# Loading fixed patterns and first operands inside the norm stage, and the first loads in order of use

**Profile.** The page is one execution under the profiler, slowest core; times in us unless marked ns, Lnnn a source line. Parts: engine busy times, 40 slices in busy tenths (PEclk is TensorE's granted clock), DMA queues, the critical chain, the costliest instruction groups (busy, mean ns, idle before and its releaser), DMA issues.

```text
span 590.7 us, 19030 instructions
## 1 busy us (share of the span) xinstructions
PE 517.6 (88%) x6378; PEld 385.9 (65%) x6378; DVE 428.5 (73%) x1190; ACT 351.0 (59%) x792; POOL 300.8 (51%) x302
## 2 busy tenths in 40 slices
PE   3999996489989999999999999999999997987740
PEld 2554543367767777777777777777777765966530
DVE  3688886899969999998988889889898642222110
ACT  3677774236666766767667676676676684332200
POOL 6598886400006663362362352467777730665562
PEclk9999999569999999999999999999999999999985
DMA  5477775913524336245245245265362343878945
GB/s 182 140 220 211 234 220 142 251 50 81 128 68 82 93 94 165 71 112 162 72 113 158 61 121 157 63 148 132 106 162 63 103 119 96 182 153 190 243 71 155
DMA packets 108636, 79.35 MB, mean 134 GB/s; under 512 B 16173, under 2 KB 103423, under 8 KB 108400
## 3 DMA queue, kind: packets, MB, share of 16 engines
q1 hardware_dynamic: 99888, 74.46, 46.1%
q0 software_dynamic: 8704, 4.32, 5.3%
HBM read 50.71 MB, written 30.08 MB: 137 GB/s over the span
## 4 chain that ended last, share of the span: by engine, by line
PE 54%; DMA 14%; POOL 11%; issue 11%; DVE 3%; SPq 3%; ACT 1%; POOLq 1%; DVEq 0%; ACTq 0%
PE PS L673 14%; DMA sum_rows<-xn,meta_i 10%; PE PS L567 9%; PE PS L612 8%; PE PS L609 6%; POOL shared L1107 5%; PE PS L624 4%; PE PS L569 3%; POOL parts L1110 3%; PE PS L655 2%; PE PS L644 2%; PE PS L621 2%; DVE mx L1009 2%; POOL slot_rows L1170 2%; PE PS L650 1%
## 5 line engine op out<-in xcount | busy, mean ns | idle before, releaser
L1009 DVE TENSOR_REDUCE mx<-PS 128x4 f32<-128x1024 f32 (+7 forms) x256 | 186.1, 751 | 34.1 <-PE PS L569 32.0
L775 ACT ACTIVATE shared<-PS 128x1024 f32<-128x1024 f32 x128 | 131.0, 1023 | 51.3 <-PE PS L612 47.4
L1170 POOL DMA_INDIRECT slot_rows<-stage x128 | 126.8, 990 | 41.2 <-issue 39.1
L567 PE MATMUL PS<-kr,qbd 96*128 96x224 f16 (+6 forms) x896 | 109.1, 222 | 15.1 <-DVE qbd L895 8.5
L673 PE MATMUL PS<-shared,vp 128*32 128x256 f32 (+1 forms) x2048 | 109.8, 332 | 0.2 <-ACT shared L781 0.2
L569 PE MATMUL PS<-kr,qbd 128*128 128x32 f16 x1024 | 107.2, 182 | 0.0
L781 ACT ACTIVATE shared<-PS 128x512 f32<-128x512 f32 x128 | 76.2, 596 | 51.4 <-DVE PS L1002 47.1
L1117 POOL TENSOR_TENSOR shared<-shared,b_all 128x512 f32<-128x512 f32 x16 | 20.6, 1286 | 158.5 <-DMA shared<-x 158.4
L567 PEld LDWEIGHTS PS<-kr,qbd 96*128 96x128 f16 x896 | 80.6, 100 | 18.9 <-DVE qbd L895 8.7
L569 PEld LDWEIGHTS PS<-kr,qbd 128*128 128x128 f16 x1024 | 82.7, 98 | 1.3
L673 PEld LDWEIGHTS PS<-shared,vp 128*32 128x32 f32 x2048 | 53.7, 109 | 38.2 <-issue 8.2
(11 more groups left out here) (106 smaller groups left out, 766.5 us busy)
## 6 DMA issues: line engine op xcount, KB each, us to landing
qk_parts<-parts SPq DMA_DIRECT2D x16, 512.0 KB, 3.3
qb<-qk_parts SPq DMA_DIRECT2D x48, 128.0 KB
kr<-qk_parts SPq DMA_DIRECT2D x48, 128.0 KB
qm<-qk_parts SPq DMA_DIRECT2D x48, 128.0 KB
kp<-qk_parts SPq DMA_DIRECT2D x192, 32.0 KB
stage<-xd SPq DMA_DIRECT2D x16, 268.0 KB
x_in<-x SPq DMA_DIRECT2D x16, 256.0 KB, 3.2
xd<-xn SPq DMA_DIRECT2D x16, 256.0 KB, 3.3
```

The costliest lines, as they stand in the source:

```text
L567: nc.tensor.matmul(view[:, g, 0:CH * i], qbd[b_][0:KR_ROWS, g, i].rearrange("p h q -> p (h q)"), kr[v][0:KR_ROWS, g, b_ * T:b_ * T + CH * ...
L775: nc.scalar.activation(p0[q].rearrange("p h t -> p (h t)"), bank(0, 2), ACT.Exp, scale=SCALE).then_inc(p0_exp, 1)
L1009: nc.vector.reduce_max(mx[:, b_, :, i], view[:, :, 0:CH * (i + 1)], AX).then_inc(mx_done, 1)
L1170: nc.gpsimd.indirect_dma_start(slot_dram, bass.IndirectOffsetOnAxis(ap=stage[v][:].bitcast(I32)[:, t, ROW + c:ROW + c + 1], axis=0), stage ...
```

**Old kernel.**

| what | value |
|---|---|
| time, median of 3 runs | 592.88 us (591.96 to 595.85) |
| span of the profiled execution | 590.7 us |
| TensorE busy (matmul) | 517.6 us, 88% |
| VectorE / ScalarE / GpSimd busy | 428.5 / 351.0 / 300.8 us |
| TensorE busy, 20 to 80 us (three stretches of 20 us) | 18.9, 18.5, 18.9 us |
| TensorE busy, 100 to 110 us; granted clock | 1.47 us; 0.57 |
| granted clock, 110 to 120, 120 to 130, 130 to 140 us | 0.50, 0.57, 1.00 |
| DMA engines' mean busy share, 60 to 80 us | 0.75 (226 GB/s) |
| x load of a pair: 256 KB, issue to landing | 3.2 us (median) |
| VectorE's spread of one head (qbd, line 895) | 526 ns mean of 128 |

**Reference program.**

```python
xn = _layernorm(x, axis=-1)
x = x + _L0_attn_ref(xn, ...) + _L0_ffn_ref(xn, ...)
# attention, per batch and head
q = q * rope + _rotate(q) * (1.0 - rope)        # k likewise
att = jnp.einsum('bhtd,bhsd->bhts', q, k) * (1.0 / math.sqrt(DH))
att = softmax(where(causal, att, -inf))
y = einsum('bhts,bhsd->bhtd', att, v) @ Wproj.T + bproj
```

**Patch.** The identity matrix becomes the first column block of the packed constants and is loaded by itself; epsilon leaves the packed constants and is written by a memset on VectorE. SyncE issues x of pair 0, the identity, x of pair 1, the weights of v and router, those of q and k, then the rest of the constants; six further loads (biases, output weights, masks) follow step 2. The twelve pattern loads move from behind step 14 to behind step 4. The operands of pair 0's maxima are loaded behind step 13, those of pair 1's behind step 14, and pair 0's main operands behind step 15 (before: behind steps 15, 16 and 17). TensorE waits for each weight load on its own semaphore.

```diff
--- before.py
+++ after.py
@@ -80,16 +80,15 @@
     sign = np.where(np.arange(P) % 2 == 0, -1.0, 1.0).astype(np.float32)[:, None]
     rows = np.arange(P)
     f = {}
+    f["ident"] = np.eye(P, dtype=np.float32)
     f["rope"] = rt
     f["rope1"] = (np.float32(1.0) - rt) * sign
-    f["ident"] = np.eye(P, dtype=np.float32)
     f["order"] = np.tile(8.0 - np.arange(NE), (P, TILES))
     f["grp"] = np.tile(np.arange(TILES) // (TILES // NGRP) * CAP, (P, 1))
     f["tok"] = rows[:, None] + P * np.arange(TILES)[None, :]
     f["dump"] = NTOK + rows[:, None] + P * np.arange(DUMP // P)[None, :]
     f["expert"] = np.tile(np.arange(NE * SPU) // SPU, (P, 1))
     f["head_rows"] = np.stack([(rows < KR_ROWS) & (rows // DH % HG == hh) for hh in range(HG)], 1)
-    f["eps"] = np.full((P, 1), EPS)
     at, parts = {}, []
     n = 0
     for name, a in f.items():
@@ -202,6 +201,7 @@
         cf = sb("cf_sb", [P, a["cf"].shape[1]])
         def const(name):
             return cf[:, at[name][0]:at[name][1]]
+        eps = sb("eps_sb", [P, 1])
         before = sb("before_sb", [P, P], F16)
         ones16 = sb("ones16", [P, P], F16)
         cmask = sb("cmask_sb", [P, P], F16)
@@ -260,6 +260,7 @@
             return PS[:, 512 * k:512 * (k + n)]
 
 
+        s_eps = sem("eps_set"); s_ident = sem("ident_loaded"); s_vr = sem("w_vr_loaded"); s_wqk = sem("w_qk_loaded")
         s_cf = sem("const_loaded"); s_w = sem("weights_loaded"); s_init = sem("patterns_loaded")
         s_zero = sem("zeroed"); kp_zero = sem("kp_zeroed"); s_vzero = sem("v_zeroed"); s_vones = sem("v_ones")
         s_fill = sem("slot_fill_set"); s_dump0 = sem("dump_rows_zeroed"); s_slot0 = sem("slot_rows_set")
@@ -341,18 +342,12 @@
         def _(sp):
 
             sp.dma_start(x_in[0][:], x_v[0]).then_inc(x_loaded[0], 16)
-            sp.dma_start(cf[:], a["cf"]).then_inc(s_cf, 16)
-            sp.dma_start(w_qk[:], a["w_qk"]).then_inc(s_w, 16)
-            sp.dma_start(w_vr[:], a["w_vr"]).then_inc(s_w, 16)
-            sp.dma_start(b_qk[:], a["b_qk"]).then_inc(s_w, 16)
-            sp.dma_start(b_v[:], a["b_v"]).then_inc(s_w, 16)
-            sp.dma_start(w_o[:], a["w_o"]).then_inc(s_w, 16)
-            sp.dma_start(b_o[:], a["b_o"]).then_inc(s_w, 16)
-            sp.dma_start(before[:], a["before"]).then_inc(s_w, 16)
-            sp.dma_start(cmask[:], a["cmask"]).then_inc(s_w, 16)
-            sp.dma_start(big_id[:], a["big_id"]).then_inc(s_w, 16)
-
+            sp.dma_start(const("ident"), a["cf"][:, 0:P]).then_inc(s_ident, 16)
             sp.dma_start(x_in[1][:], x_v[1]).then_inc(x_loaded[1], 16)
+            sp.dma_start(w_vr[:], a["w_vr"]).then_inc(s_vr, 16)
+            sp.dma_start(w_qk[:], a["w_qk"]).then_inc(s_wqk, 16)
+            sp.dma_start(cf[:, P:], a["cf"][:, P:]).then_inc(s_cf, 16)
+            sp.dma_start(b_qk[:], a["b_qk"]).then_inc(s_cf, 16)
             sp.wait_ge(s_zero, 2)
             sp.wait_ge(s_fill, 2)
             sp.dma_start(acc_dram[NTOK:].rearrange("(t p) d -> p t d", p=P),
@@ -379,10 +374,14 @@
 
             for n in range(3):
                 norm(n, n % 2, n // 2)
-            with sp.Fori(0, 6) as it:
-                norm(it * 2 + 3, 1, it + 1)
-                norm(it * 2 + 4, 0, it + 2)
-
+            sp.dma_start(b_v[:], a["b_v"]).then_inc(s_w, 16)
+            sp.dma_start(w_o[:], a["w_o"]).then_inc(s_w, 16)
+            sp.dma_start(b_o[:], a["b_o"]).then_inc(s_w, 16)
+            sp.dma_start(before[:], a["before"]).then_inc(s_w, 16)
+            sp.dma_start(cmask[:], a["cmask"]).then_inc(s_w, 16)
+            sp.dma_start(big_id[:], a["big_id"]).then_inc(s_w, 16)
+            norm(3, 1, 1)
+            norm(4, 0, 2)
             sp.wait_ge(kp_zero, 8)
             for i in range(2):
                 sp.dma_start(kr[i][KR_ROWS:P, :, :].rearrange("p g t -> p (g t)"), a["kmask"]).then_inc(s_init, 16)
@@ -412,15 +411,21 @@
                         src = part_rows(n, part)[DH * hh:DH * hh + DH]
                         sp.dma_start(kp[v][hh][r0:r0 + DH], src).then_inc(kp_loaded[v], 16)
 
+            with sp.Fori(0, 4) as it:
+                norm(it * 2 + 5, 1, it + 2)
+                norm(it * 2 + 6, 0, it + 3)
+
+            norm(13, 1, 6)
             sp.wait_ge(s_init, 16 * 12)
-            norm(15, 1, 7)
             sp.wait_ge(parts_stored[0], 16)
             load_max_operands(0, 0)
-            norm(16, 0, 8)
+            norm(14, 0, 7)
             sp.wait_ge(parts_stored[1], 16)
             load_max_operands(1, 1)
+            norm(15, 1, 7)
+            load_main_operands(0, 0)
+            norm(16, 0, 8)
             norm(17, 1, 8)
-            load_main_operands(0, 0)
             norm(18, 0, 9)
             sp.wait_ge(parts_stored[0], 16 * PAIRS // 2)
             sp.wait_ge(parts_stored[1], 16 * PAIRS // 2)
@@ -502,13 +507,15 @@
 
         @block.tensor
         def _(pe):
-            pe.wait_ge(s_cf, 16)
-            pe.wait_ge(s_w, 16 * 9)
+            pe.wait_ge(s_ident, 16)
             ident = const("ident")
 
             def norm(n, u, h):
                 w = 1 - u
                 if within(n, 1, PAIRS + 1):
+                    if isinstance(n, int) and n == 1:
+                        pe.wait_ge(s_vr, 16)
+                        pe.wait_ge(s_wqk, 16)
                     pe.wait_ge(xt_done, n)
                     need(pe, v_kept, 2 * (n - 1))
                     need(pe, lg_kept, 2 * (n - 1))
@@ -535,6 +542,7 @@
             sweep(pe, norm, 0, 2, 16, 17)
 
             pe.wait_ge(s_init, 16 * 12)
+            pe.wait_ge(s_w, 16 * 6)
             pe.wait_ge(rot_done, 4 * PAIRS)
             pe.wait_ge(v_kept, 2 * PAIRS)
             pe.wait_ge(lg_kept, 2 * PAIRS)
@@ -705,8 +713,8 @@
                     act.wait_ge(mv_done, TP * (n + 1))
                     need(act, rstd_done, n)
                     if isinstance(n, int) and n == 0:
-                        act.wait_ge(s_cf, 16)
-                    nc.scalar.activation(dev[:], mv[:, :, 1], ACT.Sqrt, bias=const("eps")).then_inc(dev_done, 1)
+                        act.wait_ge(s_eps, 1)
+                    nc.scalar.activation(dev[:], mv[:, :, 1], ACT.Sqrt, bias=eps[:]).then_inc(dev_done, 1)
                 if within(n, 1, PAIRS + 1):
                     for s in range(2):
                         act.wait_ge(v_ps, 2 * (n - 1) + s + 1)
@@ -824,6 +832,7 @@
 
         @block.vector
         def _(dve):
+            nc.vector.memset(eps[:], EPS).then_inc(s_eps, 1)
             nc.vector.memset(zero_tile[:], 0.0).then_inc(s_zero, 1)
             nc.vector.memset(ones16[:], 1.0).then_inc(s_zero, 1)
             dve.wait_ge(s_zero, 2)
@@ -831,8 +840,7 @@
 
             def rotate(n, u, j):
                 if isinstance(n, int) and (n, j) == (2, 0):
-                    dve.wait_ge(s_w, 16 * 9)
-                    dve.wait_ge(s_cf, 16)
+                    dve.wait_ge(s_cf, 32)
                 dve.wait_ge(proj_ps, 4 * (n - 2) + j + 1)
                 if within(n, 4, 99):
                     need(dve, low_done, 2 * (n - 3))
@@ -878,6 +886,7 @@
                 norm(n, n % 2, n // 2)
 
 
+            dve.wait_ge(s_w, 16 * 6)
             nc.vector.tensor_scalar(bv_wide[:], zero_tile[:, 0:P], b_v[:, 0:1], None, ALU.add).then_inc(bv_done, 1)
             dve.wait_ge(ball_ps, 1)
             nc.vector.tensor_tensor(b_all[:], bank(7)[:, 0:D], b_o[:], ALU.add).then_inc(ball_done, 1)
```

**Outcome.** About level: a run takes 0.48% more time than it did.

| | kernel before | changed kernel |
|---|---|---|
| time, median of 17 runs each | 594.85 us (590.6 to 598.29) | 597.71 us (594.16 to 602.98) |
| ratio, 95% interval | | 1.0048 (1.0025 to 1.0071) |
| span of the profiled execution | 590.7 us | 594.1 us |

The change makes the kernel slower by half a per cent, 2.9 us (0.0048 x 594.85; 1.5 to 4.2 us by the interval). The lines of the changed kernel that answer to the earlier trace rows follow. First the timeline of its first 8 us (start, length in us, engine, line, operation, idle time before and what ended it).

The account below looks back on a forecast made before the run. TensorE was taken to bound attention and be over 90% busy in the norm stage, so a shift of attention's start reaches the end nearly whole; -2 -4 -1 +3.5 +2 = -1.5, so 591.4 us, range 585 to 597.

Parts of the forecast that it names:

- the size of this stall: Norm stage: x queues behind twelve pattern loads on SyncE, stalling one pair by 2 to 5 us, say +3.5.
- slow case: Norm stage: x lands behind slow pattern packets, both stalls reach 5 us, TensorE's clock falls in the gaps: +4, 597 us.
- The second stall: End of norm stage: maxima operands before x of pair 15 add 3.5 us of issue, stalling some 2 us.
- The start: First loads: epsilon set by memset and x pair 1 loaded third instead of twelfth win about 2 us.
- The tail: Before the first maximum product: patterns and operands loaded earlier; bias row and four spreads take 5.9 instead of 9.3 us; -4.
- the clock: Before attention: a shorter stretch at the lower clock, taken as -1 us.

**Why the prediction was wrong.**

The forecast was 591 us (585 to 597), a gain of 1.5 us from a start of 592.88 us; the kernel is 0.48% slower, 597.71 against 594.85 us. The main cause: twelve pattern loads in one burst behind step 4 of the norm stage hold up the x load of the next pair, VectorE waits 6.77 us for it, and the stage runs 7.4 us later from there to its end. With only these loads back behind step 14 the stall is gone and the kernel takes 587.8 us, 1.15% less than the kernel before (ratio 0.981 to 0.996); with the same loads dealt out two at a time it takes 587.63 us (0.9839 to 0.993).

Term by term, from the landmarks of the two traces:

- The step that failed is the size of this stall. It was forecast at 2 to 5 us, taken as 3.5; it is 7.4. The mechanism was named (SyncE issues in order, x goes out late and queues behind the patterns), but 3.5 us is little more than the late issue less the slack (4.6 - 1.8 us), and the queue behind the patterns was put at next to nothing. x went out at 35.67 us, 4.6 us late against the schedule of the kernel before (32.46 less the 1.43 us won at the start), with 2.2 us of slack (5.4 us from issue to use, 3.2 us of transfer): that is 2.4 us. Then it took 7.6 instead of 3.2 us to arrive: 4.4 us more. Together 6.8 us, the wait that the profile shows. The warning stood in the rows of the kernel before: there the last pattern load lands 6.47 us after SyncE is through with the burst, while the DMA engines move only 12 to 45 GB/s from 92 us on. An estimate from these rows alone, with x there no sooner than the last pattern and 5.0 us from an x load's issue to its use, would have been 4.6 + 6.5 - 5.0 = 6.1 us.
- That second part, the slow arrival, comes from the form of the loads, long rows on few partitions, and this was shown: with twelve loads of the same bytes spread over 128 partitions in that place, x arrived 3.0 us after its issue and the stage lost 3.64 us instead of 7.40. In the changed kernel the DMA engines were fully busy at 97 to 164 GB/s, against 285 to 294 in the kernel before. Whether the long rows or the few partitions do it was not separated. The Trainium skill, page "SBUF — State Buffer", section "Door 1: The DMA port swizzle", says that a transfer's rate depends on how many of the 16 ports its partitions reach; by its table partitions 96 to 127 reach eight, and 96 to 99 a single one. The trace agrees in direction; no run here counts ports.
- It was also not a matter of that one load's place. With the x load of pair 6 ahead of the burst, pair 7 waited 5.58 us instead and the first exponential came at 126.94 instead of 127.41 us.
- TensorE's clock fell too: after some 6 idle us it was at the low level (0.50) until about 49 us. The forecast had this only in its slow case. It can be little of the 7.4 us: 6.85 of them were lost by the statistics of pair 6 (5.79 us behind pair 5's before, 12.64 now), by which time the clock had only just fallen, and only 0.55 from there to pair 9.
- The second stall, pair 15's x behind six operand loads, was forecast at 2 us and is 2.3 us there, but most of it doesn't reach attention: from pair 15's statistics to the bias row it takes 11.52 instead of 13.14 us, so 1.6 us come back and 0.7 stay. That this is the stall being made good is seen in the other kernels: without the early operand loads the stretch takes 13.14 and 13.15 us, as before, and in the four others with early operand loads, where pair 15 waits 1.5 to 2.1 us, 11.65 to 12.26 us. The sum took this stall at its full length.
- The start was forecast at -2 us and is -1.4 us in this execution, -1.6 to -3.0 us in six others with the same start. The new order at the start alone gave 591.33 against 594.14 us (0.9911 to 0.9984), and all of the 2.7 us that its trace shows at pair 3 reach attention. Right within this spread.
- The tail was forecast at -4 us for the loads that no longer stand in it and -1 us for the clock. From the bias row to the first exponential it gained 4.4 us: the operands are there when VectorE comes (1.2 instead of 4.7 us from the bias row to the first spread), and four spreads took 3.7 instead of 4.7 us. Nothing came from the clock: it was low for some 27 us before (101 to 129) and is low for some 24 us now (107 to 131), but from the first maximum product to the first exponential it takes 16.5 us before and 16.6 us now, as VectorE is busy for 19.2 of the 20 us from 110 to 130 in both.

The sum is -1.4 + 7.4 + 0.7 - 4.4 = +2.3 us at the first exponential (the trace shows +2.23). The time of the whole kernel is 2.9 us longer by the medians (3.4 us in the two executions traced), so the shift of attention's start did reach the end, as forecast; the rest is within what single executions differ by. With 3.5 in place of 7.4 the sum would have been -1.6, next to the forecast; that the other terms fit so well in sum is luck: the start and the tail brought 0.6 us less each than forecast (2 and 5 us), and the second stall cost 1.3 us less. The range ended at 597 us and missed by 0.7 us; it stood on a start of 592.88 us, and moved to the median of all 17 runs it would have ended at 599. It is the 3.9 us by which the first stall exceeds its term that turn the gain into a loss. The slow case was worked out with a stall of at most 5 us.

Either move of the tail's loads shortens the tail, and the second adds next to nothing to the first. From pair 14's statistics to the first exponential it takes 44.34 us with the patterns and the operands late (as before), 41.77 us with the operands alone early, 40.83 us with the patterns alone early, and 40.61 us with both. With the patterns alone early the whole kernel took 594.66 us, next to 594.14 us for the kernel before (ratio 0.996 to 1.0035), since the stall is still in it. Whether the medians hide a small loss from the early operands beside early patterns stays open.

**What to carry to other kernels.**

A load moved off the tail into a pipelined stage can be paid in that stage by the prefetch behind it: compare the burst's issue time plus its landing time, as the trace of the kernel before shows it, with the time that the prefetch has from its issue to its use (here 4.6 + 6.5 against 5.0 us). The loads here, with rows of 4 and 8 KB on 4 or 32 partitions, landed slowly in a burst and held up what was queued behind them; dealt out two per step, the same loads turned 0.5% slower into 1.15% faster. Moving one urgent load ahead of the burst only moved the wait to the next one (5.58 us). A stall near the end of a pipelined stage may be made good in part by its last steps, as 1.6 of 2.3 us were here; one in its middle was not.

**What the runs showed of the hardware.**

The same spread of one head on VectorE takes 0.47 us while GpSimd stands still and up to 1.48 us beside a GpSimd tensor operation. With the patterns behind step 14 the stores of the halves were late (ScalarE waited 8.32 us for one of them, and GpSimd 6.12 us for ScalarE), GpSimd had nothing to do, and five spreads took 2.06 us; with the patterns dealt out GpSimd worked beside them and five took 5.91 us. Timelines of these two kernels:

```profile
98.31 2.06 DVE L903 TENSOR_SCALAR qbd<-qb,cf_sb 96x1024 f16<-96x1024 f16 x5
...
102.47 2.45 POOL L1118 TENSOR_TENSOR parts<-shared,parts 128x512 f16<-128x512 f32 x2 [6.12 <-ACT parts L739]
```

```profile
99.33 5.91 DVE L910 TENSOR_SCALAR qbd<-qb,cf_sb 96x1024 f16<-96x1024 f16 x5
99.46 2.87 POOL L1122 TENSOR_TENSOR shared<-shared 128x512 f32<-128x512 f32 x2
```

The Trainium skill, page "SBUF — State Buffer", section "SBUF: two separate sides", says that VectorE and GpSimd share one pair of ports that, for certain instructions of theirs, whichever starts first holds for its whole instruction. The times of the spreads agree with it; no run here shows the ports. The kernel with late patterns was 1.0 us ahead of the one with dealt-out patterns at the first spread (98.31 against 99.33 us) and 4.0 us ahead at the first maximum product (100.03 against 104.00 us), but only 0.7 us ahead at the first exponential, so the faster spreads won nothing in the end.

The gain at the start differs between executions of programs that are the same up to there: the statistics of pair 3 came between 17.28 and 18.80 us in the seven traces with the new start. The first products with the weights of q and k show it; of the changed kernel, and of the one with the new start alone:

```profile
11.18 3.62 PE L530 MATMUL PS<-xt,w_qk_sb 128*128 128x512 f32 x4
```

```profile
11.34 2.44 PE L530 MATMUL PS<-xt,w_qk_sb 128*128 128x512 f32 x4
```

Later groups of four take 1.88 us. The granted clock reads 1.00 in these stretches, and why the first group takes longer isn't shown. In the seven traces it took 2.35 to 3.62 us, and the three with 3.62 us have the latest statistics of pair 3 (18.48 us and later). Between the two kernels shown, pair 3's statistics are 1.3 us apart (18.80 and 17.50 us): so much of the start's gain in a single execution is chance.
